# Inverse roots of retention's last five statistics: ScalarE and VectorE in place of GpSimd

## The diff under test

For n from 16 to 20 GpSimd's five instructions are gone. ScalarE, right behind its square in the same step (`squared_diff`), waits for the variance and issues four small instructions: two of scale and bias, a logarithm, an exponential that writes the seed twice. VectorE, at the place in `ret(n)` where it made the scalars of the earlier steps, waits for the seed and issues five small reductions, each behind the one before: two of the Newton step, its product, and the two that make the mean's term. One constant more is set at the start.

```diff
             def ret(n):
-                if n < ROOTS_FROM:
-                    pool.wait_ge(scal_ready, n + 1)
-                else:
-                    roots(n)
-                    pool.wait_ge(scal_ready, n + 1)
+                pool.wait_ge(scal_ready, n + 1)
...
+            def seeds(n):
+                k = n - ROOTS_FROM + 1
+                act.wait_ge(var_ready, n + 1)
+                if k > 1:
+                    act.wait_ge(rstd_ready, n)
+                nc.scalar.activation(t_root[:, 0:TILES, 3], var[:, n % 2, TILES:2 * TILES], ACT.Identity, bias=eps_s[:, 0:1],
+                                     scale=1.0 / DIM)
+                nc.scalar.activation(t_root[:, TILES:, 3], var[:, n % 2, 2 * TILES:], ACT.Identity, bias=ret_c[:, 1:2],
+                                     scale=1.0 / DIM).then_inc(r_scaled, 1)
+                act.wait_ge(r_scaled, k)
+                nc.scalar.activation(t_root[:, :, 0], t_root[:, :, 3], ACT.Ln).then_inc(r_eps, 1)
+                act.wait_ge(r_eps, k)
+                nc.scalar.activation(t_root[:, :, 1:3], t_root[:, :, 0].unsqueeze(2).to_broadcast([P, 2 * TILES, 2]), ACT.Exp,
+                                     scale=-0.5).then_inc(r_root, 1)
...
                 if n < SEQS + 2:
                     squared_diff(n)
+                if ROOTS_FROM <= n < SEQS + 2:
+                    seeds(n)
...
                     squared_diff(n)
+                    seeds(n)
                     squares(Tile(0, 0, 2))
...
                     squared_diff(n)
+                    seeds(n)
                     step(Tile(0, 0, 4))
                 if n == SEQS + 4:
                     squared_diff(n)
+                    seeds(n)
...
+                else:
+                    k = n - ROOTS_FROM
+                    dve.wait_ge(r_root, k + 1)
+                    nc.vector.tensor_reduce(out=t_step[:, :, 0], in_=t_root[:, :, 1:5], axis=AXX, op=ALU.mult).then_inc(r_nm, 1)
+                    dve.wait_ge(r_nm, 2 * k + 1)
+                    nc.vector.tensor_reduce(out=t_root[:, :, 0], in_=t_step[:, :, :], axis=AXX, op=ALU.add).then_inc(r_nm, 1)
+                    dve.wait_ge(r_nm, 2 * k + 2)
...
                 if n < ROOTS_FROM:
                     nc.vector.reciprocal(r_st[:, m, :, 1], std[:, m, :]).then_inc(rstd_ready, 1)
-                    dve.wait_ge(rstd_ready, n + 1)
-                    nc.vector.tensor_reduce(out=r_nb[:, m, :, 0], in_=r_st[:, m, :, 0:3], axis=AXX, op=ALU.mult).then_inc(nb_step, 1)
-                    dve.wait_ge(nb_step, n + 1)
-                    nc.vector.tensor_reduce(out=nbias[:, m, :], in_=r_nb[:, m, :, :], axis=AXX, op=ALU.add).then_inc(scal_ready, 1)
+                else:
+                    nc.vector.tensor_reduce(out=r_st[:, m, j, 1], in_=t_root[:, :, 0:2], axis=AXX, op=ALU.mult).then_inc(rstd_ready, 1)
+                dve.wait_ge(rstd_ready, n + 1)
+                nc.vector.tensor_reduce(out=r_nb[:, m, j, 0], in_=r_st[:, m, j, 0:3], axis=AXX, op=ALU.mult).then_inc(nb_step, 1)
+                dve.wait_ge(nb_step, n + 1)
+                nc.vector.tensor_reduce(out=nbias[:, m, j], in_=r_nb[:, m, j, :], axis=AXX, op=ALU.add).then_inc(scal_ready, 1)
```

More of the change, by code:

```diff
@@ L227, in build @@
         e_tmp = sb("e_tmp", [P, 6, NT])
-        minus_half8 = sb("minus_half8", [P, 2 * TILES])
         eps_t, minus_half, minus_one = (sb(n, [P, TILES]) for n in ("eps_t", "minus_half", "minus_one"))
@@ L235, in build @@
         r_nb = sb("r_nb", [P, 2, 3 * TILES, 2])
+        t_root, t_step = sb("t_root", [P, 2 * TILES, 5]), sb("t_step", [P, 2 * TILES, 2])
         var, std, nbias = (sb(n, [P, 2, 3 * TILES]) for n in ("var", "std", "nbias"))
@@ L346, in build @@
         N_CONSTS, N_TABLES, N_RET_W, N_ATTN_W, N_FFN_W = 3, 3, 3, 3, 4
-        SETUPS = 17
+        SETUPS = 18
         H_STEPS = 5
@@ L467, in _ @@
                 (minus_half[:, :], -0.5),
-                (minus_half8[:, :], -0.5),
+                (t_root[:, :, 4:5], -0.5),
+                (t_step[:, :, 1:2], 1.5),
                 (minus_one[:, :], -1.0),
@@ L521, in affine @@
                 return last
[L523 to L539, removed]
-            def ret(n):
-                if n < ROOTS_FROM:
-                    pool.wait_ge(scal_ready, n + 1)
-                else:
-                    roots(n)
-                    pool.wait_ge(scal_ready, n + 1)
+            def ret(n):
+                pool.wait_ge(scal_ready, n + 1)
                 if n < SEQS:
@@ L1050, in ret @@
                                             decay_s[:, :].unsqueeze(1).to_broadcast([P, TILES, P]), ALU.mult).then_inc(decayed, 1)
+                m, j = n % 2, kinds(n) if n < SEQS else slice(TILES, 3 * TILES)
                 if n < ROOTS_FROM:
-                    m = n % 2
+                    j = slice(0, 3 * TILES)
                     dve.wait_ge(std_ready, n + 1)
[L1054 to L1057, removed]
@@ L1058, in ret @@
-                    if n > 4:
-                        dve.wait_ge(on_ready, n - 4)
-                    nc.vector.reciprocal(r_st[:, m, :, 1], std[:, m, :]).then_inc(rstd_ready, 1)
-                    dve.wait_ge(rstd_ready, n + 1)
-                    nc.vector.tensor_reduce(out=r_nb[:, m, :, 0], in_=r_st[:, m, :, 0:3], axis=AXX, op=ALU.mult).then_inc(nb_step, 1)
-                    dve.wait_ge(nb_step, n + 1)
-                    nc.vector.tensor_reduce(out=nbias[:, m, :], in_=r_nb[:, m, :, :], axis=AXX, op=ALU.add).then_inc(scal_ready, 1)
+                else:
[5 more added lines that the diff above has]
+                    dve.wait_ge(r_nm, 2 * k + 2)
@@ new lines, in ret @@
+                if n > 1:
+                    dve.wait_ge(xn_ready, min(n - 1, SEQS))
+                if n > 6:
+                    dve.wait_ge(stream, n - 6)
+                if n > 4:
+                    dve.wait_ge(on_ready, min(n - 4, SEQS))
+                if n < ROOTS_FROM:
+                    nc.vector.reciprocal(r_st[:, m, :, 1], std[:, m, :]).then_inc(rstd_ready, 1)
+                else:
+                    nc.vector.tensor_reduce(out=r_st[:, m, j, 1], in_=t_root[:, :, 0:2], axis=AXX, op=ALU.mult).then_inc(rstd_ready, 1)
```

## The program it belongs to

```python
def _layernorm(x, axis=-1, eps=1e-05):
    m = jnp.mean(x, axis=axis, keepdims=True)
    v = jnp.var(x, axis=axis, keepdims=True)
    return (x - m) / jnp.sqrt(v + eps)

# x: (16, 512, 128)
def _L0_attn_ref(x, Wq, bq, Wk, bk, Wv):
    q = jnp.einsum('bsh,oh->bso', x, Wq) + bq
    k = jnp.einsum('bsh,oh->bso', x, Wk) + bk
    v = jnp.einsum('bsh,oh->bso', x, Wv)
    D = decay_mask(seq_len, GAMMA, x.dtype)
    scores = jnp.einsum('bqh,bkh->bqk', q, k) * D[None]
    return jnp.einsum('bqk,bkh->bqh', scores, v)

x = x + _layernorm(_L0_attn_ref(_layernorm(x), ...))      # retention
x = x + _layernorm(_L0_ffn_ref(_layernorm(x), ...))       # two layers of attention and feed-forward
```

## The kernel as it stood

| what | before |
|---|---|
| time, median of 3 runs | 1438.96 us (1434.9 to 1440.02) |
| the profiled execution: time, span | 1444.06 us, 1442.3 us |
| TensorE matmuls busy, whole span | 1360.0 us (94%) |
| VectorE busy | 1097.6 us (76%) |
| ScalarE busy | 1212.4 us (84%) |
| GpSimd busy | 1042.0 us (72%) |
| in 130 to 150 us: TensorE, VectorE, ScalarE, GpSimd busy | 15.24, 13.43, 13.45, 17.93 of 20 us |
| granted TensorE clock in 95 to 105, 105 to 117, 117 to 130, 130 to 150 us | 0.83, 0.72, 1.00, 0.74 |

### Its profile

One profiled execution on the slowest core, in us unless ns is written; L12 is line 12 of the kernel. 1 busy time (PEld: TensorE's weight loads), 2 busy tenths in 40 slices (PEclk: granted clock), 3 DMA queues, 4 the chain that ended last, 5 costly groups with the idle time before them and its releaser, 6 DMA issues.

```text
span 1442.3 us, 44300 instructions
## 1 busy us (share of the span) xinstructions
PE 1360.0 (94%) x14991; PEld 1103.3 (76%) x15023; DVE 1097.6 (76%) x3161; ACT 1212.4 (84%) x3927; POOL 1042.0 (72%) x980
## 2 busy tenths in 40 slices
PE   7988899999999999989998999999999999998997
PEld 6976677777777777777886777777777777777786
DVE  6867788888888888874545888888888888884566
ACT  5766899999999999975565999999999999985676
POOL 5878888878887888772322888788878887783566
PEclk9998999999999999999999999999999999999999
DMA  5101111111111111101000211111111111100012
GB/s 159 44 12 38 34 33 44 33 40 33 44 33 36 33 44 33 41 13 36 1 0 19 57 37 36 33 43 33 40 33 42 34 36 33 43 21 1 23 36 59
DMA packets 48094, 52.01 MB, mean 36 GB/s; under 512 B 6204, under 2 KB 32800, under 8 KB 48032
## 3 DMA queue, kind: packets, MB, share of 16 engines
q1 hardware_dynamic: 45296, 48.65, 13.5%
q10 hardware_dynamic: 2736, 2.58, 0.6%
HBM read 9.26 MB, written 4.19 MB: 9 GB/s over the span
## 4 chain that ended last, share of the span: by engine, by line
PE 60%; ACT 24%; issue 7%; DVE 5%; POOL 2%; DMA 1%; ACTq 0%; SPq 0%; DVEq 0%; POOLq 0%
ACT prob L714 14%; PE ps L1730 9%; PE ps L1590 9%; PE ps L1627 8%; PE ps L1602 7%; PE ps L1750 5%; PE ps L1651 5%; PE ps L1668 4%; PE ps L1703 4%; ACT sq L732 3%; ACT va L778 3%; ACT kT L772 3%; PE ps L1619 2%; PE ps L1684 2%; DMA x<-in_x_dram 1%
## 5 line engine op out<-in xcount | busy, mean ns | idle before, releaser
L714 ACT ACTIVATE prob<-ps,smax 128x128 f32<-128x128 f32 x1024 | 366.0, 391 | 6.5 <-DVE smax L1252 6.5
L1258 DVE TENSOR_TENSOR sT<-ps,tab 128x512 f32<-128x512 f32 x512 | 326.0, 678 | 44.4 <-ACT sq L732 42.0
L512 POOL TENSOR_TENSOR prob<-prob,rsum 128x512 f32<-128x512 f32 x256 | 266.3, 1041 | 104.7 <-DVE rsum L1244 104.6
L497 POOL TENSOR_TENSOR qk_sum<-sT 128x1024 f32<-128x1024 f32 x128 | 302.3, 2362 | 52.0 <-DVE sT L1258 51.0
L1590 PE MATMUL ps<-wqkv_hl,hT 128*128 128x512 f32 x1152 | 332.9, 415 | 1.6 <-DVE u L1365 1.1
L505 POOL TENSOR_TENSOR qk_sum<-qk_sum,rn 128x512 f32<-128x512 f32 x256 | 261.8, 1044 | 68.0 <-DVE rn L1312 62.9
L714 ACT ACTIVATION_READ_ACCUMULATOR prob<-ps,smax 128x1 f32 x1024 | 237.0, 231 | 0.0
L1590 PEld LDWEIGHTS ps<-wqkv_hl,hT 128*128 128x128 f32 x1152 | 199.6, 191 | 30.8 <-issue 2.2
L1252 DVE TENSOR_REDUCE smax<-ps 128x4 f32<-128x512 f32 x256 | 175.1, 684 | 48.6 <-PE ps L1627 46.4
L723 ACT ACTIVATE pT<-ps 128x512 f32<-128x512 f32 x256 | 160.9, 629 | 42.0 <-PE ps L1602 41.6
L1602 PE MATMUL ps<-id_f,prob 128*128 128x128 f32 x1024 | 166.5, 286 | 9.0 <-POOL prob L512 6.3
(11 more groups left out here) (205 smaller groups left out, 2486.5 us busy)
## 6 DMA issues: line engine op xcount, KB each, us to landing
vb<-va SPq DMA_DIRECT2D x224, 128.0 KB, 2.2
xpair<-xf SPq DMA_DIRECT2D x64, 128.0 KB, 2.0
x<-in_x_dram SPq DMA_DIRECT2D x16, 256.0 KB, 2.8
out_dram<-x SPq DMA_DIRECT2D x15, 256.0 KB, 2.3
wqkv_s<-in_wqkv_dram SPq DMA_DIRECT2D x1, 768.0 KB, 4.7
wqkv_s<-in_wqkv_dram ACTq DMA_DIRECT2D x1, 768.0 KB, 4.5
w_s<-in_w_dram ACTq DMA_DIRECT2D x2, 341.0 KB
rot_s<-in_rot_dram SPq DMA_DIRECT2D x1, 512.0 KB, 6.0
```

The costliest lines, as they stand in the source:

```text
L497: nc.gpsimd.tensor_tensor(qk_sum[:, :, :], qk_c[:, :, :], qk_s[:, :, :], ALU.add).then_inc(summed, 1)
L512: nc.gpsimd.tensor_tensor(part, part, rsum[:, a * PAIRS:(a + 1) * PAIRS].unsqueeze(2).to_broadcast([P, PAIRS, P]), ALU.mult).then_inc(pn_r ...
L714: last = nc.scalar.activation(prob[:, j, :], ps[:, 3 + a, i * P:(i + 1) * P], ACT.Exp, bias=smax[:, j:j + 1], accum_out=psum_p[:, j:j + 1])
L1258: return nc.vector.tensor_tensor(dst[:, w, :].rearrange("p a (h d) -> p a h d", d=DH)[:, :, :, to:to + n], ps[:, w, :].rearrange("p a (h d ...
```

## A guess before measuring

It took GpSimd's chain of waits as the limit from 137 to 158 us, then ScalarE. Terms -5.8 - 0.6 + 3.6 + 0.5 = -2.3 us, about 1 us arriving: 1438 us, range 1433 to 1443.

## Measured

The edit hardly moved the run time (+0.17%).

The change is slower by about a sixth of a per cent: median 1440.61 us in 22 runs against 1438.19 us in 22 runs of the kernel before, ratio 1.0017 with a 95% interval of 1.0009 to 1.0025, which is +2.4 us (1.3 to 3.6). The profiled execution shows the opposite, a span of 1434.7 us against 1442.3 us: the 129th of VectorE's row maxima, the first behind the middle of the program, starts 153.4 us behind the 125th instead of 159.1 us, in a stretch that the change does not touch, and the granted TensorE clock in 640 to 700 us was 0.97 instead of 0.91.

A forecast was written before the change was run, and what follows sets the result against it.

The forecast's parts named there:

- The place of the change: Five steps between about 98 and 153 us; the loop behind them keeps its work, so a few microseconds at most.
- The gain, put at 6.4 us: GpSimd's roots go: two of five sets, 5.8 us, lie on the path, plus about 0.6 us of the first.
- The cost, put at 3 x 1.2 us on ScalarE and 0.5 us on VectorE: ScalarE's variance wait and four instructions: 1.2 us in each of steps 18 to 20; VectorE's reductions: 0.5 us, step 17.
- VectorE hides under ScalarE's delay, but for 0.5 us: VectorE's five chained reductions hold back the rotation 0.5 us in step 17; elsewhere they hide under ScalarE's delay.
- ScalarE becomes the new limit, which leaves about 1 us: ScalarE, 4 us late by step 20, limits until GpSimd's old end at 158 us; about 1 us saving remains.

## Looking back

### Why the prediction was wrong

**The main cause.** ScalarE's wait for the variance and its four small instructions, ahead of the squares and copies that feed VectorE, TensorE and GpSimd, are what makes the change slower. With them alone, VectorE's Newton steps left out, the kernel was 2.3 us slower than before (ratio 1.0016, interval 1.0004 to 1.0028), as the whole change in the same rounds (1.0014). With them left out and VectorE's five reductions kept it was 5.6 us faster (0.9961, 0.9948 to 0.9975). With neither part, GpSimd's roots simply gone, it was 9.1 us faster (0.9937, 0.9917 to 0.9956). So the removal gave about 9 us, and what was put in its place took all of that and 2.4 us more. Whether the wait, the four instructions or their place ahead of the squares matters most was not tried separately.

**The place of the change: right.** The prediction put the effect into the steps between 98 and 153 us and called it a few microseconds. It was +2.4 us (ratio 1.0017), and the 1440.6 us measured lie inside its range of 1433 to 1443 us. The direction was wrong: it said 1 us faster. That the time is inside the range is in part luck: the gain and the cost both came out larger than they were put down, and the errors cancel in part.

**The gain, put at 6.4 us: the size within the interval, the place wrong.** It counted the last two of GpSimd's five sets of roots (5.8 us) and 0.6 us of the first. With nothing in their place the gain was 9.1 us (6.3 to 12.0). By the two profiles, 5.1 us of it came between steps 16 and 18 (16.09 instead of 21.21 us), where the prediction had 0.6 us, and 3.9 us behind step 19 (11.57 instead of 12.26 us, and 15.27 instead of 18.46 us). In the kernel before, the chain of waits runs through the whole first set, from 101.89 to 104.69 us, and its power is one piece of it (start and length in us):

```profile
102.45 1.68 POOL r_st L535
```

Whether the gain shrinks once ScalarE is late is not settled. With the added work in place on ScalarE and VectorE, putting the roots back on GpSimd cost 1.0041 - 1.0017 = 0.24%, 3.5 us, against the change as first measured, but 1.0041 - 0.9992 = 0.49%, 7 us, against the change with one constant set later, which ran in the same rounds. In the change GpSimd waits 3.62, 2.63 and 4.45 us for VectorE's reciprocal of the exponentials' sums, where before it was busy with roots.

**The cost, put at 3 x 1.2 us on ScalarE and 0.5 us on VectorE: the step that failed.** The length of one delay was right. From VectorE's difference to ScalarE's next work it was 1.63 us in place of 0.32 us in step 18, 3.25 in place of 1.97 in step 19, 1.78 in place of 0.49 in step 20: 1.3 us each. The count was wrong. Steps 16 and 17 have the same delay (1.62 us in place of 0.32 us, and 1.63 us in place of 0.35 us), and the prediction had nothing of ScalarE for them: it went by the old chain of waits, which there ran through GpSimd and TensorE. Step 17 before and after:

```profile
110.66 0.17 DVE L1014 TENSOR_REDUCE r_diff<-stats 128x8 f32<-128x16 f32 x1
...
111.01 0.28 ACT L819 ACTIVATE e_tmp<-ps 128x128 f32<-128x128 f32 x1
```

```profile
108.89 0.18 DVE L1015 TENSOR_REDUCE r_diff<-stats 128x8 f32<-128x16 f32 x1
...
110.52 0.26 ACT L815 ACTIVATE e_tmp<-ps 128x128 f32<-128x128 f32 x1
```

The chain of waits of the change runs through ScalarE's small instructions in all five steps; the first of the four in each:

```profile
102.41 0.30 ACT t_root L800
...
109.63 0.30 ACT t_root L800
...
121.41 0.30 ACT t_root L800
...
132.13 0.30 ACT t_root L800
...
145.80 0.30 ACT t_root L800
```

Five delays are 6.5 us if all count. The cost was larger still. By single profiles, ScalarE's part alone lost against neither part 2.3 us between steps 16 and 18 (18.37 against 16.09 us), 2.9 us in each of the next two intervals and 1.3 us in the last, 9.4 us in all. By the run times it cost 1.0016 - 0.9937 = 0.79%, about 11 us; the two intervals allow 8 to 15 us, and the two kernels ran on different chips. On the chip of the run with neither part, the change with one constant set later was 0.9992 - 0.9937 = 0.55%, 8 us, behind it.

**What the sum left out: TensorE's clock.** The rest goes with it, as far as the traces show; this is argued. While TensorE waits for ScalarE's copies it idles (13.02 and 14.93 us busy in 130 to 150 us in two profiles of the change, against 17.83 us with neither part), and its granted clock falls to the lower level, 1.2 of 2.4 GHz, more often. Between 95 and 170 us it stood at half clock for 3.3 us with neither part, and for 17.2 and 20.5 us in two profiles of the change. The chain of waits of the change runs over such work; 32 score matmuls are one piece of it, the first two at the lower clock for part of their time (granted clock 0.67 and 0.56), the last in the loop at the full clock (1.00; start and length in us):

```profile
139.88 1.54 PE ps L1639 x32
...
150.93 1.71 PE ps L1639 x32
...
168.46 1.03 PE ps L1639 x32
```

An extra 14 to 17 us at half clock can, as an estimate, cost at most half of that, 7 to 8.5 us. Of a cost of 8 to 11 us the delays leave 1.5 to 4.5 us to explain, which is within that. No run held the clock fixed, so the division between the two is argued, not shown. Before the change there were 20.5 us at half clock too: with the roots gone and nothing in their place 3.3 us were left, and with the replacement 17.2 and 20.5 us.

**"VectorE hides under ScalarE's delay, but for 0.5 us": not contradicted.** ScalarE's part alone and the whole change took the same time within their intervals (1.0016 and 1.0014), which are too wide to tell 0.5 us from nothing. Without ScalarE's part VectorE's five reductions are not free: 0.9961 against 0.9937, about 3.5 us, with intervals that overlap.

**"ScalarE becomes the new limit, which leaves about 1 us": the right mechanism, a wrong balance.** The last stretch, from step 20's difference into the loop, did shrink, from 18.46 us to 17.15 and 17.17 us; but it was 15.27 us with neither part, and the two steps ahead of it grew: from 9.44 to 10.73 and 12.00 us, and from 12.26 to 13.67 and 13.98 us. The prediction saw that the gain would not arrive, but left 1 us of saving where there was a loss.

**A theory that fell: the start.** The change sets one more constant at the start, and its profile has the first transposes' copy 0.5 us later (11.61 instead of 11.12 us). Setting it in step 2 gave 0.9992 (0.9979 to 1.0006) once and 1.0010 (0.9999 to 1.0021) the next time, beside 1.0014 for the change itself: no difference that these runs can see. And the kernel without ScalarE's part sets as many constants at the start as the change and was 5.6 us faster than before. An effect of half a microsecond is not excluded.

### What to carry to other kernels

Instructions that are moved off a busy engine have to be priced in the program order of the engine that takes them: 0.9 us of tiny activations plus a 0.3 us wait, put ahead of the work that three other engines wait for, cost more than taking 2.9 us per step off GpSimd gave. The chain of waits of the old kernel says which removal helps, not which addition hurts; count an in-order wait in every step it is issued in. Running the kernel with neither the old work nor the new separates the two sums; here a net of +2.4 us stands for a gain of about 9 us and a cost of about 11 us.

### What the runs showed of the hardware

- GpSimd's power on 128 x 8 elements took 1.65 to 1.67 us, each of the four products and sums around it 0.20 to 0.21 us: the power is more than half of a set's 2.9 us.
- Four small activations, the third and the fourth each waiting for the one before, took 0.89 us, and five dependent reductions of VectorE started 0.20 to 0.22 us apart. The hand-over of the difference to ScalarE and of its square back to VectorE took 0.53 us in all (120.67 to 121.20 us).
- The granted TensorE clock of a stretch scatters between executions of one kernel. Two profiles of the change had 18.99 and 20.22 us from step 16 to 18, with a granted clock of 1.00 and 0.86 in 105 to 117 us; from step 16 into the loop they differ by 2.8 us, more than the change is worth. The loss of 2 us was seen in medians of 12 and more runs against runs of before in the same rounds.
